# Stacking queries by DMA, splitting weights by expert and reordering units in the first element

## The chip, the cores and the metric

One core of a Trainium2 chip (trn2). The metric is the device time of the whole program in microseconds (us); a run that is profiled has also a span, from the first to the last instruction.

## The reference

Two layers over x of shape 4 x 512 x 128, each an attention and a feed-forward block with a residual and a layer norm behind it. Only the first attention is touched by the change; only the order of work that prepares the first feed-forward's weights is.

```python
# layer 0 attention: 16 query heads on 4 key heads, 8 wide, causal
q = x @ Wq + bq;  k = x @ Wk + bk;  v = x @ Wv + bv
attn = softmax(where(causal, (q / sqrt(8)) . k, -1e10));  out = attn . v
x = layernorm(x + (layernorm(out) * ln_g + ln_b) @ Wo + bo)
# layer 0 ffn: top 2 of 4 usable experts, 704 wide
x = layernorm(x + sum_e cw[e] * ((silu(x @ w1[e]) * (x @ w3[e])) @ w2[e]))
# layer 1: causal attention with 64-wide queries, then 128 -> 512 -> 128 with sin and relu
```

## The kernel before

The four batch elements are worked one after another, each of 512 tokens in four tiles of 128 (NT = 4). From element 1 on, layer 1 of the element before is woven into layer 0 of the present one; element 0 has nothing beside it. There is no planner: every engine has its own instruction list, written by hand, and semaphores join them. An engine that waits holds everything behind it on its own list.

**Exact scores.** q and k are kept as three bf16 parts each (`qparts`, `kparts`). A product with all nine pairs of parts needs them stacked over partitions: `qstack` and `kstack` hold 72 rows (9 terms x 8), and three more rows, 96 to 98, that hold the negated row maxima of the queries, again in three bf16 parts. From element 1 on the stacks are made by DMA through `q_scr` and `k_scr` in DRAM (`restack`, L427). In element 0 TensorE makes them (`stack_first`, L913): a matmul with a selection matrix for each head and part into PSUM, and one copy of ScalarE out of it (L766). STACK_FIRST lists ten such stacks: two for k, and two halves for each of the four q tiles.

**Maxima.** `scores_for_max` (L894) makes the scores of a group of heads in two PSUM banks, and VectorE's `maxima` (L1376, the reduce is L1381) takes the row maxima. There are 22 groups: two for tile 0, four for tile 1, eight each for tiles 2 and 3. Two pairs of banks alternate, so group j needs the maxima of group j - 2. Behind a tile's last group, `max_parts` (L1385, four small VectorE operations, L1389 to L1393, each waiting for the one before) splits the maxima into bf16 parts, `transpose_max` (L936) turns them into rows on TensorE, `max_rows` (L650) copies them on ScalarE, and SP moves them into the stack (`restack_max`, L446).

**Units.** `exact_unit` (L956) makes 1024 columns of scores for two key heads and one key block, with the maxima subtracted; `exps` (L659) takes the exponentials, and `values` (L985) multiplies by v. Tile 0 has the units 0 and 1, tile 1 has 2 to 5; in element 0 they all use the banks 5 and 6, one after the other, while tiles 2 and 3 are still being searched for maxima (`first_tiles`, L1177). Units from 6 on use the banks of the maxima and wait for the last of these. The buffer of the exponentials lies over the loaded expert weights, so the exponentials of unit 4 wait until GpSimd has used the weights w3, and those of unit 7 until it has used w1 (L664).

**Weights.** GpSimd starts the loads of w1 and w3 (L584), ScalarE rounds them to a high part (L774), GpSimd subtracts for the low part (L590): four pieces, two of 2560 and two of 256 elements a partition. SP loads the small weights first, f2 last among them, then waits for w1 and w3, then loads the down weights (L487) and the next element's x (L425), and only then serves the row transfers of the maxima. The counter of the small weights (f2 among them) is what GpSimd waits for ahead of the addition that makes `xres` (L547), and the next x load waits for that.

Of the kernel before, what the change touches and what calls it, by code (L numbers as in the profile page):

```python
# [39 lines left out]
P = 128  # L40
# [41 lines left out]
ROW_BANKS = (7, 4, 4, 5)  # L82
# [8 lines left out]
STACK_FIRST = [("k", 0, 0), ("k", 0, 1)] + [("q", t, half) for t in range(NT) for half in range(2)]  # L91
SIN_STACK, ROW_STACK, HI_STACK = 3, 5, (5, 5, 5, 6)
# [76 lines left out]
def build(nc, x, Wq0, bq0, Wk0, bk0, Wv0, bv0, ln_g, ln_b, Wo0, bo0, gate_w, w1, w2, w3,  # L169
          Wq1, Wk1, Wv1, fW1, fb1, theta, w_real, w_imag, fW2, fb2, out):  # L170
    ctx = ExitStack()
    with ctx:
# [113 lines left out]
        w_sel = sem("w_sel")  # L286
        pe_stack = sem("pe_stack")
# [129 lines left out]
        def _(sp):  # L417
# [62 lines left out]
            for half in range(2):  # L480
                load(wq1[:, half, :], Wq1)
                load(wk1[:, half, :], Wk1)
            load(f2[:], fW2.rearrange("(f p) d -> p f d", p=P))
# [27 lines left out]
        def _(pool):  # L511
# [76 lines left out]
            for n, (w, part) in enumerate(((1, 0), (1, 1), (0, 0), (0, 1))):  # L588
                pool.wait_ge(w_hi, n + 1)
                gp.tensor_tensor(up_parts(up_lo[w])[part], staged[w][part], up_parts(up_hi[w])[part].bitcast(FP32),  # L590
                                 ALU.subtract).then_inc(w_lo, 1)
# [33 lines left out]
        def _(act):  # L625
# [131 lines left out]
            for n, (which, t, half) in enumerate(STACK_FIRST):  # L757
# [13 lines left out]
                for i, (w, piece) in enumerate(highs):  # L771
                    if HI_STACK[i] == n:
                        act.wait_ge(w_up_in[w], 16)
                        sc.activation(up_parts(up_hi[w])[piece], staged[w][piece], ACT.Copy).then_inc(w_hi, 1)  # L774
                if n == ROW_STACK:
                    max_rows(0, 0)
            max_rows(0, 1)
# [3 lines left out]
            def element(b, more, back):  # L781
# [3 lines left out]
                for n in range(NQ):  # L785
                    exps(b, n)
                    if first(b) and n == 2:
                        max_rows(b, 2)
                    if first(b) and n == 7:
                        max_rows(b, 3)  # L790
                    if back and n == X1[1]:
                        qk1_out(prev)
                    if back and n == X1[2]:
                        v1_out(prev)
                    for k in range(NB1 - 1):
                        if back and A1[k] == n:
                            exp1(prev, k)
                    if n == Z_AT[0] + 1:
                        zT_out(b, 0)
# [58 lines left out]
        def _(pe):  # L858
# [54 lines left out]
            def stack_first(n):  # L913
# [8 lines left out]
                if n == ROW_STACK + 2:  # L922
                    pe.wait_ge(act_mrow, 1)
# [12 lines left out]
            def transpose_max(b, t=None):  # L936
                if first(b):
                    pe.wait_ge(dve_mrow, t + 1)
                    if t == 0:
                        pe.wait_ge(act_stack, ROW_STACK + 1)  # L940
                    elif t == 1:
                        pe.wait_ge(act_stack, len(STACK_FIRST) - 1)
# [42 lines left out]
            def values(b, n):  # L985
# [7 lines left out]
                if kb == t:  # L993
                    if t == 0:
                        pe.wait_ge(dve_part, 3 * b + 3)
                        if first(b):
                            pe.wait_ge(act_mrow, 1)
# [179 lines left out]
            def first_tiles():  # L1177
# [6 lines left out]
                for n in (4, 5):  # L1184
                    stack_first(n)
                pe.wait_ge(act_stack, 6)
                for j in TILE_GROUPS[1]:
                    scores_for_max(0, j)
                transpose_max(0, 0)
                for n in (6, 7, 8):  # L1190
                    stack_first(n)
                pe.wait_ge(act_stack, 8)
                for k, j in enumerate(TILE_GROUPS[2]):
                    scores_for_max(0, j)
                    if k == 1:
                        stack_first(9)
                        transpose_max(0, 1)
                    if k in (3, 5, 7):
                        exact_unit(0, (k - 3) // 2)
                pe.wait_ge(act_stack, 10)  # L1200
                for k, j in enumerate(TILE_GROUPS[3]):
                    scores_for_max(0, j)
                    if k == 0:
                        transpose_max(0, 2)
                    if k in (1, 3, 5):
                        exact_unit(0, 3 + (k - 1) // 2)
                    if k == 4:
                        values(0, 0)

            def element(b, more, back):  # L1210
# [15 lines left out]
                for n in range(FIRST_UNIT[2] if first(b) else 0, NQ):  # L1226
# [4 lines left out]
                    for step in range(1 if first(b) else 0, NS - 1):  # L1231
# [566 lines left out]
```

## Time and profile before

| | us |
|---|---|
| median of three runs | 548.14 (545.87 to 550.21) |
| profiled execution | 547.0 |
| its span | 545.3 |

| engine | busy us | share of the span |
|---|---|---|
| PE (TensorE) | 496.5 | 91% |
| DVE (VectorE) | 362.0 | 66% |
| ACT (ScalarE) | 246.0 | 45% |
| POOL (GpSimd) | 80.3 | 15% |

Busy time is a mean over stages with different limits. The stage of the change is the first 65 us of 545. SP's DMA issues are not counted as busy time of an engine. The share of full clock that TensorE was granted is given for stretches of the span.

### The profile page before, as it was taken

What the parts mean: (1) busy time and instruction counts of PE and PEld (TensorE: products, weight loads), DVE (VectorE), ACT (ScalarE), POOL (GpSimd) and SP (SyncE); (2) the same over time, 40 slices, a digit from 0 to 9 for tenths busy, and PEclk for the clock granted to TensorE, in tenths of its full rate; (3) what the DMA queues carried; (4) which work ended last, traced back from release to release, by engine and by line L of the source; (5) the groups of instructions that cost most, each with busy time, mean ns of one, the idle gap of its engine ahead of it and who ended that gap; (6) DMA issues with size and microseconds to landing.
All of it is one profiled execution on the core that took longest, in us unless ns stands there. A gap on an engine that the chain in (4) does not pass through costs nothing.

```text
span 545.3 us, 8582 instructions
## 1 busy us (share of the span) xinstructions
PE 496.5 (91%) x3369; PEld 367.1 (67%) x3369; DVE 362.0 (66%) x875; ACT 246.0 (45%) x382; POOL 80.3 (15%) x106
## 2 busy tenths in 40 slices
PE   7877898999999989999999889999999799989883
PEld 4663225889864467879854468879844578889673
DVE  5488747658965677668955668589856658514565
ACT  4673484440037746630058648420087457300343
POOL 7082132000002230000013130000023110000010
PEclk9997999999999989999999989999999899999999
DMA  4720001600000014010000033000000000000000
GB/s 106 267 64 2 3 1 37 128 1 2 1 4 1 1 37 111 0 40 1 2 3 1 1 79 66 1 21 1 5 0 1 1 2 1 0 20 2 0 1 19
DMA packets 13248, 14.11 MB, mean 26 GB/s; under 512 B 2465, under 2 KB 12136, under 8 KB 12992
## 3 DMA queue, kind: packets, MB, share of 16 engines
q1 hardware_dynamic: 12664, 10.68, 8.1%
q0 software_dynamic: 544, 2.88, 1.4%
q8 instruction: 26, 0.43, 0.3%
q14 instruction: 14, 0.11, 0.1%
HBM read 10.84 MB, written 2.52 MB: 25 GB/s over the span
## 4 chain that ended last, share of the span: by engine, by line
PE 66%; DVE 19%; issue 6%; ACT 6%; POOL 3%; POOLq 0%; DVEq 0%; ACTq 0%
PE ps L1073 12%; DVE negmax L1381 8%; PE ps L863 7%; PE ps L864 7%; PE ps L865 7%; PE ps L1007 6%; PE ps L981 5%; PE ps L909 4%; ACT hidT L669 3%; PE ps L905 2%; PE ps L1157 2%; POOL ln_s L564 2%; PE ps L1131 2%; PE ps L1090 1%; PE ps L892 1%
## 5 line engine op out<-in xcount | busy, mean ns | idle before, releaser
L1381 DVE TENSOR_REDUCE negmax<-ps 128x2 f32<-128x768 f32 (+3 forms) x88 | 97.6, 1126 | 19.1 <-PE ps L909 17.4
L669 ACT ACTIVATE hidT<-ps 128x1024 f32<-128x1024 f32 x80 | 78.9, 1029 | 50.1 <-PE ps L981 49.9
L1073 PE MATMUL ps<-down,hidT 128*128 128x128 f32 x768 | 97.8, 276 | 1.6 <-DVE hidT L1489 1.6
L1073 PEld LDWEIGHTS ps<-down,hidT 128*128 128x128 f32 x768 | 94.4, 191 | 3.3 <-DVE hidT L1489 2.0
L1489 DVE TENSOR_TENSOR hidT<-silu,ps 128x512 f32<-128x512 f32 x88 | 59.6, 685 | 43.4 <-PE ps L865 30.1
L564 POOL TENSOR_TENSOR ln_s<-ln_s,power 128x1 f32<-128x1 f32 (+2 forms) x36 | 26.8, 744 | 386.7 <-DVE ln_s L1328 309.3
L700 ACT ACTIVATE silu<-ps 128x512 f32<-128x512 f32 x88 | 52.1, 598 | 49.1 <-PE ps L865 48.9
L863 PE MATMUL ps<-x_hi,up_hi 128*128 128x512 f32 x176 | 71.3, 405 | 0.0
L864 PE MATMUL ps<-x_lo,up_hi 128*128 128x512 f32 x176 | 69.4, 394 | 0.0
L865 PE MATMUL ps<-x_hi,up_lo 128*128 128x512 f32 x176 | 69.3, 394 | 0.0
L909 PE MATMUL ps<-kstack,qstack 96*128 96x128 bf16 (+3 forms) x256 | 57.3, 304 | 0.0
L981 PE MATMUL ps<-qstack,kstack 128*128 128x512 bf16 x160 | 49.5, 384 | 3.8 <-ACT hidT L669 1.9
L905 PE MATMUL ps<-future_h,ident_h 128*128 128x128 bf16 (+2 forms) x176 | 43.6, 248 | 6.5 <-ACT qstack L766 2.2
L1007 PE MATMUL ps<-hidT,vext 128*32 128x512 f32 x320 | 40.8, 602 | 0.2 <-ACT hidT L669 0.2
L657 ACT ACTIVATE mparts<-ps 48x512 bf16<-48x512 f32 x3 | 1.8, 591 | 86.1 <-PE ps L952 86.1
L865 PEld LDWEIGHTS ps<-x_hi,up_lo 128*128 128x128 f32 x176 | 33.5, 190 | 7.3
L863 PEld LDWEIGHTS ps<-x_hi,up_hi 128*128 128x128 f32 x176 | 33.7, 191 | 6.9 <-DVE hidT L1489 0.3
L864 PEld LDWEIGHTS ps<-x_lo,up_hi 128*128 128x128 f32 x176 | 33.6, 191 | 6.4
L909 PEld LDWEIGHTS ps<-kstack,qstack 96*128 96x128 bf16 x256 | 24.1, 99 | 10.6 <-issue 1.0
L981 PEld LDWEIGHTS ps<-qstack,kstack 128*128 128x128 bf16 x160 | 13.5, 99 | 24.3 <-ACT hidT L669 13.0
L905 PEld LDWEIGHTS ps<-future_h,ident_h 128*128 128x128 bf16 x176 | 17.5, 100 | 12.2 <-DVE negmax L1381 5.6
L892 PE MATMUL ps<-ident 128*128 128x128 f32 x176 | 23.3, 286 | 0.0
(202 smaller groups left out, 715.3 us busy)
## 6 DMA issues: line engine op xcount, KB each, us to landing
qstack<-q_scr SPq DMA_DIRECT2D x9, 384.0 KB
hidT<-in_L_ffn_w POOLq DMA_DIRECT2D x2, 1408.0 KB, 10.0
down<-in_L_ffn_w SPq DMA_DIRECT2D x4, 320.0 KB, 3.7
q_scr<-qparts SPq DMA_DIRECT2D x9, 128.0 KB
xin<-in_L_attn_x SPq DMA_DIRECT2D x4, 256.0 KB, 4.6
out<-y SPq DMA_DIRECT2D x4, 256.0 KB, 2.3
kstack<-k_scr SPq DMA_DIRECT2D x27, 32.0 KB
f<-in_L_ffn_W SPq DMA_DIRECT2D x2, 256.0 KB, 7.8
```

The costliest lines, as they stand in the source:

```text
L669: sc.activation(probs[:, slot(n), :].rearrange("p (a n) -> p a n", a=2), ps[:, pair:pair + 2, :], ACT.Exp, scale=SCALE0).then_inc(act_exp, 1)
L700: sc.activation(silu[:, m % 3, :], ps[:, W1_BANKS[m], :], ACT.Silu).then_inc(act_silu, 1)
L863: mm(dst, hi, vhi, start=True, stop=False)
L864: mm(dst, hi, vlo, start=False, stop=False)
L865: return mm(dst, lo, vhi, start=False, stop=True)
L905: mm(bank[:, :, qt * P:n], ident_h[:], future_h[:, 0:hn, :], start=True, stop=False, skip_group_check=True)
L909: last = mm(bank[:, k, :], qstack[0:ROWS, h, cols(qt)], kstack[0:ROWS, h % H, 0:n], start=False, stop=True, skip_group_check=True)
L981: last = mm(bank, kstack[:, h, cols(kb)], qstack[:, h::H, cols(t)], start=not masked, stop=True, skip_group_check=True)
L1007: last = mm(ps[32 * h:32 * h + 32, PV_BANKS[t], :], vext[:, kb, h, :], probs[:, slot(2 * n + h // 2), h % 2 * S:(h % 2 + 1) * S], start=(k ...
L1073: last = mm(ps[:, DOWN_BANKS[t], cols(e)], hidT[:, EXPERT_TILES[e][j], cols(t)], down[:, e * (FULL + 1) + j, :], start=(e == 0 and j == 0) ...
L1381: ve.tensor_reduce(negmax[:, qt, h0:h0 + 2 * hn].rearrange("p (a h) -> p a h", a=2), ps[:, pair:pair + 2, 0:hn * n].rearrange("p a (h n) - ...
L1489: ve.tensor_tensor(hidT[:, m, :], silu[:, m % 3, :], ps[:, W3_BANKS[m], :], ALU.mult).then_inc(dve_hid, 1)
```

## The change

All of it is in element 0 and its preparations.

- The q stacks of tiles 2 and 3 no longer come from TensorE and ScalarE. SP stores columns 256 to 511 of each of the three parts to `q_scr` as soon as the part is there, waits for the three, loads them back three times, once for each group of 24 rows of the stack, and only then loads f2 and what follows. TensorE waits for these loads ahead of tile 2's groups.
- STACK_FIRST has six entries instead of ten. ScalarE's four weight copies, which stood behind the stacks 5 and 6, stand in one block behind all stacks and the first `max_rows`.
- GpSimd's four subtractions are split by expert: eight instructions of 640 and eight of 64 elements. The first waits for `dve_mrow` 2, that is for `max_parts` of tile 1.
- `transpose_max` of tile 0 comes ahead of tile 1's groups. In tile 2 the units 0, 1 and 2 follow the groups 1, 3 and 7 (before: 3, 5, 7) and `transpose_max` of tile 1 follows group 5 (before: 1). In tile 3 the units 3, 4 and 5 follow the groups 0, 2 and 4 (before: 1, 3, 5), `transpose_max` of tile 2 follows group 1 (before: 0), and the values steps 0, 1 and 2 follow the groups 3, 5 and 6. Before, step 0 followed group 4, and steps 1 and 2 came behind unit 7.
- ScalarE's copies of the maxima rows, and the banks of rows 0 and 1, follow this order.

```diff
-ROW_BANKS = (7, 4, 4, 5)
+ROW_BANKS = (4, 7, 4, 5)
-STACK_FIRST = [("k", 0, 0), ("k", 0, 1)] + [("q", t, half) for t in range(NT) for half in range(2)]
-SIN_STACK, ROW_STACK, HI_STACK = 3, 5, (5, 5, 5, 6)
+STACK_FIRST = [("k", 0, 0), ("k", 0, 1)] + [("q", t, half) for t in range(2) for half in range(2)]
+SIN_STACK = 3
@@ SP, behind the small weights and ahead of f2
+            late = slice(2 * P, 4 * P)
+            for a in range(PARTS):
+                if a < PARTS - 1:
+                    sp.wait_ge(act_part, 2 * a + 1)
+                else:
+                    sp.wait_ge(dve_qk, 1)
+                sp.dma_start(q_scr[a].rearrange("d h n -> h d n")[:, :, late],
+                             qparts[:, a, late]).then_inc(q_late_out, 16)
+            sp.wait_ge(q_late_out, 16 * PARTS)
+            sp.wait_ge(w_zero, 2)
+            sp.wait_ge(w_cleared, 1)
+            for c in range(PARTS):
+                sp.dma_start(qstack[PARTS * HD * c:PARTS * HD * (c + 1), :, late],
+                             q_scr.rearrange("a d h n -> (a d) h n")[:, :, late]).then_inc(q_late_in, 16)
             load(f2[:], fW2.rearrange("(f p) d -> p f d", p=P))
@@ GpSimd
                 pool.wait_ge(w_hi, n + 1)
-                gp.tensor_tensor(up_parts(up_lo[w])[part], staged[w][part], up_parts(up_hi[w])[part].bitcast(FP32),
-                                 ALU.subtract).then_inc(w_lo, 1)
+                if n == 0:
+                    pool.wait_ge(dve_mrow, 2)
+                low, raw, high = up_parts(up_lo[w])[part], staged[w][part], up_parts(up_hi[w])[part].bitcast(FP32)
+                for e in range(low.shape[1]):
+                    last = gp.tensor_tensor(low[:, e], raw[:, e], high[:, e], ALU.subtract)
+                last.then_inc(w_lo, 1)
@@ ScalarE, preparations
-                for i, (w, piece) in enumerate(highs):
-                    if HI_STACK[i] == n:
-                        act.wait_ge(w_up_in[w], 16)
-                        sc.activation(up_parts(up_hi[w])[piece], staged[w][piece], ACT.Copy).then_inc(w_hi, 1)
-                if n == ROW_STACK:
-                    max_rows(0, 0)
-            max_rows(0, 1)
+            max_rows(0, 0)
+            for w, piece in highs:
+                act.wait_ge(w_up_in[w], 16)
+                sc.activation(up_parts(up_hi[w])[piece], staged[w][piece], ACT.Copy).then_inc(w_hi, 1)
@@ ScalarE, element 0
-                    if first(b) and n == 2:
+                    if first(b) and n == 1:
+                        max_rows(b, 1)
+                    if first(b) and n == 3:
                         max_rows(b, 2)
@@ TensorE, transpose_max and values
-                    if t == 0:
-                        pe.wait_ge(act_stack, ROW_STACK + 1)
-                    elif t == 1:
-                        pe.wait_ge(act_stack, len(STACK_FIRST) - 1)
+                    if t < 2:
+                        pe.wait_ge(act_stack, len(STACK_FIRST) - 1 + t)
...
-                            pe.wait_ge(act_mrow, 1)
+                            pe.wait_ge(act_mrow, 2)
@@ TensorE, first_tiles
+                transpose_max(0, 0)
                 pe.wait_ge(act_stack, 6)
                 for j in TILE_GROUPS[1]:
                     scores_for_max(0, j)
-                transpose_max(0, 0)
-                for n in (6, 7, 8):
-                    stack_first(n)
-                pe.wait_ge(act_stack, 8)
+                pe.wait_ge(q_late_in, 16 * PARTS)
                 for k, j in enumerate(TILE_GROUPS[2]):
                     scores_for_max(0, j)
-                    if k == 1:
-                        stack_first(9)
+                    if k in (1, 3, 7):
+                        exact_unit(0, k // 2 if k < 7 else 2)
+                    if k == 5:
                         transpose_max(0, 1)
-                    if k in (3, 5, 7):
-                        exact_unit(0, (k - 3) // 2)
-                pe.wait_ge(act_stack, 10)
                 for k, j in enumerate(TILE_GROUPS[3]):
                     scores_for_max(0, j)
-                    if k == 0:
+                    if k == 1:
                         transpose_max(0, 2)
-                    if k in (1, 3, 5):
-                        exact_unit(0, 3 + (k - 1) // 2)
-                    if k == 4:
-                        values(0, 0)
+                    if k in (0, 2, 4):
+                        exact_unit(0, 3 + k // 2)
+                    if k in (3, 5, 6):
+                        values(0, (3, 5, 6).index(k))
@@ TensorE, element
-                    for step in range(1 if first(b) else 0, NS - 1):
+                    for step in range(3 if first(b) else 0, NS - 1):
```

## Rows read from the trace of the kernel before

**Rows 1.** Chain of waits in order of time: start us, us, engine, tile, line.

```profile
36.36 5.52 DVE nparts L1392
62.21 1.02 PE ps L981 x4
63.40 1.85 PE ps L1007 x16
```

**Rows 2.** Timeline of VectorE: start us, us, then engine, line, operation, out<-in.

```profile
13.58 0.69 DVE L1365 TENSOR_TENSOR qparts<-silu,qparts 128x512 bf16<-128x512 f32 x1
...
33.26 2.38 DVE L1389 CAST nparts<-negmax 128x16 bf16<-128x16 f32 x1
35.67 0.65 DVE L1390 TENSOR_TENSOR nrest<-negmax,nparts 128x16 f32<-128x16 f32 x1
36.36 5.51 DVE L1392 CAST nparts<-nrest 128x16 bf16<-128x16 f32 x1
41.90 0.65 DVE L1393 TENSOR_TENSOR nparts<-nrest,nparts 128x16 bf16<-128x16 f32 x1
42.47 1.81 DVE L1381 TENSOR_REDUCE negmax<-ps 128x2 f32<-128x768 f32 x2
...
47.97 3.68 DVE L1381 TENSOR_REDUCE negmax<-ps 128x2 f32<-128x768 f32 x4 [1.60 <-PE ps L909]
51.68 0.17 DVE L1389 CAST nparts<-negmax 128x16 bf16<-128x16 f32 x1
...
52.40 5.97 DVE L1381 TENSOR_REDUCE negmax<-ps 128x2 f32<-128x1024 f32 x5
58.58 3.49 DVE L1381 TENSOR_REDUCE negmax<-ps 128x2 f32<-128x1024 f32 x3 [0.21 <-PE ps L909]
...
63.80 0.69 DVE L1400 COPY uT<-ps 128x512 f32<-128x512 f32 x1
```

**Rows 3.** Timeline of GpSimd, the subtractions.

```profile
29.98 12.53 POOL L590 TENSOR_TENSOR up_lo<-hidT,up_hi 128x2560 fp32r<-128x2560 f32 x4 [6.07 <-ACT up_hi L774]
```

**Rows 4.** The same line by itself: duration ns min/median/max.

```profile
L590 POOL TENSOR_TENSOR up_lo<-hidT,up_hi x4: 735/3168/5623, 30.0 to 41.8; 128x2560 fp32r<-128x2560 f32 x2, 128x256 fp32r<-128x256 f32 x2
```

**Rows 5.** Stretches: length, busy of PE, PEld, DVE, ACT, POOL; PEclk, DMA, GB/s.

```profile
38.40:42.60 4.20, 0.00 (x0) 0.00 (x1) 4.17 (x3) 1.02 (x1) 4.11 (x2) 0.83 0.00 0
42.60:47.80 5.20, 4.63 (x18) 2.19 (x19) 3.50 (x4) 1.48 (x3) 1.26 (x1) 0.50 0.02 4
52.40:62.10 9.70, 7.56 (x45) 2.92 (x45) 9.32 (x10) 3.57 (x5) 0.00 (x0) 1.00 0.01 1
...
197.00:199.00 2.00, 0.78 (x5) 0.76 (x5) 1.70 (x5) 0.25 (x2) 1.74 (x3) 0.80 0.06 16
```

**Rows 6.** Timeline of ScalarE, the weight copies.

```profile
27.58 4.86 ACT L774 ACTIVATE up_hi<-hidT 128x2560 fp32r<-128x2560 f32 x3
```

**Rows 7.** Timeline of SP's queue: start us, us of issue.

```profile
10.34 0.43 SPq L419 DMA_DIRECT2D f<-in_L_ffn_W  x1
...
27.14 1.29 SPq L425 DMA_DIRECT2D xin<-in_L_attn_x  x1
...
64.95 1.77 SPq L451 DMA_DIRECT2D qstack<-mparts  x3
...
93.64 0.61 SPq L435 DMA_DIRECT2D k_scr<-kparts  x1
95.87 1.16 SPq L439 DMA_DIRECT2D qstack<-q_scr  x3
```

**Rows 8.** DMA issues: count, KB each, us to landing.

```profile
f<-in_L_ffn_W SPq DMA_DIRECT2D x1, 256.0 KB, 12.2
...
xin<-in_L_attn_x SPq DMA_DIRECT2D x1, 256.0 KB, 8.3
...
qstack<-mparts SPq DMA_DIRECT2D x12, 4.0 KB, 1.7
```

**Rows 9.** Stretch of the down weights' loads, columns as in rows 5.

```profile
24.00:27.00 3.00, 2.62 (x47) 2.46 (x45) 2.21 (x6) 2.32 (x4) 0.00 (x0) 1.00 0.84 241
```

More of the change, by code:

```diff
@@ L286, in build @@
         w_sel = sem("w_sel")
+        q_late_out = sem("q_late_out")
+        q_late_in = sem("q_late_in")
         pe_stack = sem("pe_stack")
@@ L921, in stack_first @@
                     pe.wait_ge(act_stack, n - 1)
-                if n == ROW_STACK + 2:
-                    pe.wait_ge(act_mrow, 1)
                 if which == "k":
@@ L996, in values @@
                         if first(b):
-                            pe.wait_ge(act_mrow, 1)
+                            pe.wait_ge(act_mrow, 2)
                         else:
```

## The prediction, made blind

> **What bounds the kernel now.** I read the page first: TensorE is busy 91% of the span, but it is the only engine near full over the whole, and the change touches only the first 65 us, where element 0 has no other element's work beside it. So the views of that stretch count. The chain of waits [rows 1] shows there that the end is not set by TensorE: it goes through VectorE's maxima and, between the maxima of tile 1 and of tile 2, through the four small operations that split the negated maxima into bf16 parts. The timeline of VectorE [rows 2] shows what is odd: a step of this kind on 128x16 elements takes 0.17 us (at 51.68), but after tile 1 the four take 2.38, 0.65, 5.51 and 0.65 us, from 33.26 to 42.55. GpSimd's row [rows 3] is the other half: its four subtractions that form the low parts of the up weights fill 29.98 to 42.51, and their durations, 5.62 us for 2560 elements a partition and 0.73 us for 256 [rows 4], put their ends at 35.6, 36.3, 41.9 and 42.5. VectorE's four steps end at 35.64, 36.32, 41.87 and 42.55: each waited for the whole GpSimd instruction that was running, and then the next GpSimd instruction went ahead. The maxima themselves, which read PSUM, kept their pace under the same subtractions. Behind this stall TensorE stood still from 38.4 to 42.6 and its clock fell: 0.50 of full, the 1.2 GHz level, from 42.6 to 47.8 [rows 5], in which VectorE got tile 2's groups late.
>
> **The change, part by part.** I follow VectorE, as every group of its maxima is back to back or waits for something named here.
>
> 1. Tile 1's parts. GpSimd now starts its subtractions only when these four steps are done, so they cost 4 x 0.18 = 0.7 us in place of 9.3: 8.6 us off. They end at 34.0. The gate costs nothing where it stands: TensorE and ScalarE wait for the subtractions only in the exponentials of units 4 and 7 and in the experts' phase, far behind.
>
> 2. Tile 2's maxima. Today they run from 42.47 to 51.65, 9.2 us. At their own pace (the four groups at 47.97 [rows 2]) eight take 8 x 0.92 = 7.4 us: 1.8 off, if TensorE delivers at full clock. Four stacks, 96 matmuls and four copies out of PSUM, leave TensorE and ScalarE. The four weight copies of ScalarE, 4.86 us for three of them [rows 6], now come in one block at about 28.0 to 33.2, ahead of the first exponential at 34.6; this is cover enough.
>
> 3. The stacks by DMA. They must land before TensorE opens tile 2 at 32.1 (VectorE misses them only from 33.6). The third part of q is ready at 14.3 (13.58 + 0.69 [rows 2]). Its way out shares the engines with the 2.8 MB of expert weights. The nearest rows bound it: 2.2 us from the issue to the next step for such a store alone (93.64 to 95.87 [rows 7]), 12.2 us for a 256 KB load of 512-byte rows issued at 10.3 among those weights [rows 7, 8]. That load landed when the weights did, about 22.5, and I take the same moment for the stores, since they too queue until the weights are through. Then three loads, 576 KB: three issues take 1.2 us [rows 7], and at the 241 GB/s of the down weights [rows 9] the bytes take 2.4 us, with 1.7 us of latency as for the small row transfers [rows 8]; together about 28. The upper row, 8.3 us for a 256 KB load among element 1's restack [rows 8], gives 32. Either is in time: cost 0, range 0 to 2.
>
> 4. What is behind them on SP. The f2 load, the eight down loads, the next x and the first row transfer of the maxima queue behind 576 + 256 KB. Today the x issue ends at 28.43 [rows 7]. If only issues count this becomes about 30; if the queue must drain at 241 GB/s, 32. Three row transfers, 1.77 us of issue [rows 7], and 1.7 us of landing then put the first maxima rows in the stack at 33.5 to 35.5; I take 35, as the 1.29 us of the x issue, against 0.43 for another load of 256 KB (at 10.34), shows a queue already full. Unit 0 needs them, and now stands in TensorE's list after the second group of tile 2, at 33.7. TensorE takes no other group meanwhile; VectorE's two groups last to 35.8, unit 0 takes 0.9 and the next group 0.5: 0.6 us lost. GpSimd's xres addition, which waits for f2, moves to about 28, beside maxima that it does not disturb. Tile 2 ends at 34.0 + 7.4 + 0.6 = 42.0.
>
> 5. Tile 2's parts. Here the subtractions are given back. From rows 4 a piece of 640 elements takes 0.19 + 640 x 2.12 ns = 1.55 us and one of 64 takes 0.33, so from 34.1 the first large four end at 40.3, the small four at 41.6, the second large four at 47.8. VectorE's steps, arriving at 42.0, each wait for one piece and end with the pieces at about 43.2, 44.7, 46.3 and 47.8. That is 5.8 us against 0.7 today. The end is steady: arriving anywhere from 41.6 to 43.1 ends at 47.8, so what point 4 loses is mostly hidden. Unit 2's wait for the second maxima row (transposed about 39.5, copied, and issued and landed as in point 4: some 43) holds TensorE, but under this same wait.
>
> 6. Tile 3. The maxima start at 47.8 instead of 52.40 and take 8 x 1.19 = 9.5 us [rows 2] to 57.3, against 62.07. Two steps of values move in between the groups: 2 x 0.93 us [rows 1] on top of TensorE's 7.56 of 9.70 us [rows 5]; but two groups and a unit are already done while VectorE stands in point 5, about 2 us, so VectorE remains last. Gain 4.8, which is 8.6 + 1.8 of the points 1 and 2, less 0.6 and 5.1 of the points 4 and 5, and 0.1 here.
>
> 7. Behind tile 3. The 1.85 us of values at 63.40 go. The transpose of the first output tile, today 65.25 - 62.07 = 3.2 us behind the last maximum, is then released by VectorE's copy, which ends 2.4 us behind it (63.80 + 0.69 [rows 2]): 0.7 off. From there on the order is unchanged.
>
> The sum is 4.8 + 0.7 = 5.5 us. I take 0.5 off for TensorE's clock, of which below: 5.0. The profiled execution took 547.0, so 542.0 on its scale; it lies 1.1 below the median 548.14, which becomes 543.1. I say 543.
>
> **TensorE's clock.** Between 40 and 49 TensorE has only some 3 us of work by points 4 and 5. Rows 5 have two kinds of evidence: a stand of 4.2 us was followed by the low level, and so was a stretch with 0.78 us of work in 2 (197 to 199, mean 0.80). If it falls near 48, a few us of tile 3 run at 1.2 GHz, where one group, a unit and a step of values (about 0.55 + 0.43 + 0.93 us) double and no longer fit into 1.19 us.
> The Trainium skill (TensorE: Matmul & The Clock Gate, A second HAM failure mode: psum-queue depth-cycling) says that frequent short idles between groups of matmuls can make the clock swing between its two levels, which speaks for the fall.
>
> **The rivals.** (a) VectorE slips through. If a step of VectorE is served before the next piece, or tile 2 ends before 41.3 among the small pieces, point 5 costs 1 to 4 us instead of 5.8: 538.5 to 541. For it: a GpSimd instruction must be dispatched 16 times now. Against: in rows 2 and 3 the next subtraction won all three times. Chance 0.13.
> (b) The clock falls in tile 3, or GpSimd does not let VectorE in between pieces (then point 5 ends with the last at 49.3), or the first row transfer is later than 37: each takes 1.5 to 3 us off the gain: 545 to 546.5. Chance 0.22, of which the clock has 0.12 by rows 5.
> (c) Slower: the stacks are late. If the stores take 12.2 us from 15.0 and the three loads follow one after the other at 8.3 us, they land at 52; tile 2 ends at 59.5, and tile 3, its parts now undisturbed, at 69.7, 7.6 behind today, of which 0.7 come back: 555. It decides only from a landing at about 45 (tile 3 then starts at 53), as the parts of tile 2 no longer meet GpSimd behind 50. Against: the load of 12.2 us ended when the weights did, and the down weights ran at 241 GB/s right behind them [rows 9]. Chance 0.04.
> (d) No difference, because some later wait gives the gain back (the first x tile, the down weights): these land at about 35, and are wanted only behind the last units of the element. Chance 0.03.
>
> **How the numbers follow.** My forecast has 0.58, with 540.5 to 545 as its own range. The range takes in (a) below and (b) above, with 1 us for the spread of the medians: 537.5 to 547.5; only (c) and the tails lie outside. Over 1% means 5.5 us, about what can be told from no change, and the forecast lies just inside: of its 0.58 I give 0.30 to faster. Faster 0.30 + 0.13 = 0.43; within 1% 0.28 + 0.22 + 0.03 = 0.53; slower 0.04.
>
> **What would show it.** The four steps after tile 1 at 0.17 us each (point 1); the first group of tile 2 at 34.0 and no clock fall before 40 (2); a wait of TensorE for the q transfers (3) or for the maxima rows ahead of unit 0 (4); steps after tile 2 of 1.2 to 1.5 us each, ending with GpSimd's pieces at 47.8 (5), which is the number I lean on most; the last maximum at 57.3 (6), and 2.5 us from there to the first output transpose (7). I would be wrong if the steps after tile 2 were short, or if TensorE's stands let the clock fall for long.

## The result, and the profile after

| | before | after |
|---|---|---|
| median of 20 executions each, us | 549.18 (544.39 to 553.32) | 545.69 (543.67 to 548.1) |
| profiled execution, us | 547.0 | 546.57 |
| its span, us | 545.3 | 544.6 |
| its mean granted clock of TensorE | 0.982 | 0.975 |

The ratio of the times is 0.9945, with a 95% interval of 0.9928 to 0.9962: faster by 0.55%, or 3.0 us (2.1 to 3.9). I had said 543.0 us and a gain of 5.0 us. The time lies in the range that I gave, but the gain was little more than half of the forecast.

The two profiled executions differ by 0.4 us only, and that is no measure of the change: before VectorE takes its first maximum, one execution is already 2.1 us behind the other. So I read the stage from two marks inside it. The timeline of VectorE of the kernel after (start us, us, operation), which answers [rows 2]:

```profile
25.30 2.35 DVE L1392 TENSOR_REDUCE negmax<-ps 128x8 f32<-128x1024 f32 x2 [8.24 <-PE ps L928]
...
35.94 0.18 DVE L1400 CAST nparts<-negmax 128x16 bf16<-128x16 f32 x1
...
36.56 0.17 DVE L1404 TENSOR_TENSOR nparts<-nrest,nparts 128x16 bf16<-128x16 f32 x1
36.66 1.81 DVE L1392 TENSOR_REDUCE negmax<-ps 128x2 f32<-128x768 f32 x2
39.14 1.82 DVE L1392 TENSOR_REDUCE negmax<-ps 128x2 f32<-128x768 f32 x2 [0.67 <-PE ps L928]
41.29 3.55 DVE L1392 TENSOR_REDUCE negmax<-ps 128x2 f32<-128x768 f32 x4 [0.33 <-PE ps L928]
44.88 0.65 DVE L1400 CAST nparts<-negmax 128x16 bf16<-128x16 f32 x1
45.56 1.46 DVE L1401 TENSOR_TENSOR nrest<-negmax,nparts 128x16 f32<-128x16 f32 x1
47.06 1.46 DVE L1403 CAST nparts<-nrest 128x16 bf16<-128x16 f32 x1
48.55 1.46 DVE L1404 TENSOR_TENSOR nparts<-nrest,nparts 128x16 bf16<-128x16 f32 x1
49.93 4.60 DVE L1392 TENSOR_REDUCE negmax<-ps 128x2 f32<-128x1024 f32 x4
54.74 2.36 DVE L1392 TENSOR_REDUCE negmax<-ps 128x2 f32<-128x1024 f32 x2 [0.21 <-PE ps L928]
57.38 1.22 DVE L1392 TENSOR_REDUCE negmax<-ps 128x2 f32<-128x1024 f32 x1 [0.28 <-PE ps L928]
59.03 1.23 DVE L1392 TENSOR_REDUCE negmax<-ps 128x2 f32<-128x1024 f32 x1 [0.43 <-PE ps L928]
```

Three things are to be seen. The four small steps behind tile 1, 9.3 us in [rows 2], take 0.8 us from first to last. The same four behind tile 2, 0.7 us before, take 5.1 us, and they step at GpSimd's pace: 16 pieces in 14.21 us. And in tile 3 there are three gaps that end with TensorE (PE), ahead of the fifth, the seventh and the eighth group: 10.33 us in all, 49.93 to 60.26, against 9.67 with a single gap of 0.21 in [rows 2]. GpSimd's timeline of the kernel after, against [rows 3]:

```profile
36.88 14.21 POOL L610 TENSOR_TENSOR up_lo<-hidT,up_hi 128x640 fp32r<-128x640 f32 x16 [4.48 <-DVE nparts L1404]
```

The chain of waits of the kernel after (start us, us, engine, tile, line) shows what leads to the first maxima rows:

```profile
14.61 8.91 DMA q_scr<-qparts
23.54 0.88 SPq L497
...
26.10 4.96 DMA f<-in_L_ffn_W
...
31.13 1.28 POOL xres L563
32.43 0.38 SPq L427
...
34.13 3.44 DMA qstack<-mparts
...
37.62 0.39 PE ps L995
```

The q stores land at 23.5, behind the expert weights; the f2 load follows the stack loads and lands at 31.06 (26.10 + 4.96); GpSimd makes xres; the next x load waits for that, and the rows stand behind the x load. Unit 0 waits for them until 37.62. The last of the three row transfers, issued at 34.13, takes 3.44 us to land, twice the 1.7 of [rows 8].

The chain follows the wait that ended last, but that wait was short. SP's queue (start us, us of issue) was busy with the down loads until 32.18, and of SP's waits (total us, times, longest us) the one for xres is 0.2 us:

```profile
31.65 0.53 SPq L508 DMA_DIRECT2D down<-in_L_ffn_w  x1
32.43 0.38 SPq L427 DMA_DIRECT2D xin<-in_L_attn_x  x1
SPq L427 <- POOL xres L563: 0.2, 1, 0.2
```

In a second execution of the kernel after (e11 below) SP did not wait for xres at all. So what set the time of the rows' issue is the length of SP's own list: three stack loads, f2, eight down loads and x, from 23.54 to 32.81.

The stretches of the kernel after (length, busy us of PE, PEld, DVE, ACT, POOL, then the granted clock, DMA share and GB/s), against [rows 5]:

```profile
18.00:22.00 4.00, 4.00 (x36) 3.57 (x35) 0.00 (x0) 2.12 (x3) 0.00 (x0) 0.57 0.83 325
32.00:36.00 4.00, 3.65 (x17) 1.86 (x18) 3.62 (x4) 3.57 (x5) 0.40 (x1) 0.57 1.14 278
...
45.80:49.20 3.40, 3.35 (x10) 1.10 (x9) 3.33 (x3) 1.02 (x1) 3.40 (x3) 0.51 0.00 0
60.30:65.30 5.00, 3.76 (x14) 1.83 (x15) 3.25 (x13) 2.79 (x4) 2.44 (x4) 0.76 0.01 2
```

TensorE was granted half its clock (the 1.2 GHz level) for most of 18 to 22, 32 to 36 and 46 to 49, and again behind 62. Before the third fall it had stood 1.39 us, waiting for the second maxima row until 45.18. In the kernel before the clock was 1.00 over 18 to 22 and 32 to 36.

### The profile page after: what moved, and what is told of

Read it like the earlier page. It is cut to its first block, busy times and chain, and to the rows that moved or that the text cites. A ratio compares the mean times of both kernels' runs of the same rounds, so it can differ in the third digit from the quotient of the medians.

```text
span 544.6 us, 8404 instructions
## 1 busy us (share of the span) xinstructions
PE 495.7 (91%) x3273; PEld 364.7 (67%) x3273; DVE 358.0 (66%) x875; ACT 241.8 (44%) x378; POOL 82.1 (15%) x118
## 4 chain that ended last, share of the span: by engine, by line
PE 64%; DVE 17%; issue 6%; ACT 6%; DMA 3%; POOL 3%; SPq 1%; POOLq 0%; DVEq 0%; ACTq 0%
PE ps L1088 12%; PE ps L882 7%; PE ps L884 7%; PE ps L883 7%; DVE negmax L1392 6%; PE ps L1022 6%; PE ps L996 5%; PE ps L928 4%; ACT hidT L689 3%; PE ps L1172 2%; PE ps L911 2%; PE ps L924 2%; PE ps L1146 2%; POOL ln_s L580 2%; DMA q_scr<-qparts 2%
## 5 line engine op out<-in xcount | busy, mean ns | idle before, releaser
L996 PE MATMUL ps<-qstack,kstack 128*128 128x512 bf16 x160 | 50.6, 392 | 3.5 <-ACT hidT L689 1.9
L884 PEld LDWEIGHTS ps<-x_hi,up_lo 128*128 128x128 f32 x176 | 33.3, 189 | 7.3
```

The source lines that it names most:

```text
L884: return mm(dst, lo, vhi, start=False, stop=True)
L996: last = mm(bank, kstack[:, h, cols(kb)], qstack[:, h::H, cols(t)], start=not masked, stop=True, skip_group_check=True)
```

## The stage in sections

An execution can start late, and it can lose time in later elements, which the change doesn't touch (the last column ranges over 2.2 us). This table takes both out. Its marks are the first maximum of tile 0, the end of tile 1's last maximum, the end of tile 3's last maximum, the first expert matmul (`up_hi`), and the end of the span; each cell is a difference of two starts or ends in that kernel's timeline. The second row for a kernel is a further profiled execution of it. "Stage" is the sum of the three middle columns.

| kernel | tile 0 starts at | to tile 1's end | to tile 3's end | to the experts | stage | experts to the end |
|---|---|---|---|---|---|---|
| before | 23.16 | 10.07 | 28.84 | 29.15 | 68.1 | 454.1 |
| before, e8 | 24.28 | 10.07 | 28.71 | 29.15 | 67.9 | 455.0 |
| after | 25.30 | 10.60 | 24.36 | 29.29 | 64.3 | 455.1 |
| after, e11 | 25.52 | 10.07 | 24.35 | 29.15 | 63.6 | 454.1 |
| e1 | 25.82 | 10.07 | 25.72 | 29.15 | 64.9 | 455.0 |
| e2 | 25.52 | 10.08 | 26.69 | 28.51 | 65.3 | 452.9 |
| e3 | 25.54 | 10.06 | 26.86 | 28.53 | 65.5 | 452.9 |
| e4 | 26.08 | 10.07 | 23.71 | 28.50 | 62.3 | 452.9 |
| e5 | 26.01 | 10.06 | 33.94 | 28.50 | 72.5 | 452.9 |
| e6 | 25.65 | 10.06 | 23.46 | 30.76 | 64.3 | 453.9 |
| e7 | 22.99 | 10.08 | 22.27 | 29.15 | 61.5 | 455.0 |
| e9 | 21.17 | 10.07 | 22.98 | 28.50 | 61.6 | 452.9 |
| e10 | 22.69 | 10.06 | 21.17 | 28.52 | 59.8 | 453.0 |
| e12 | 23.04 | 10.07 | 22.28 | 29.14 | 61.5 | 453.8 |

The stage of the change became shorter by 3.7 us in one pair of executions (68.0, the mean of before, less 64.3) and by 4.4 in the other.

## The experiments

My theory: the gain is GpSimd's wait alone, which ends the lock between its subtractions and VectorE's small steps; the DMA stacks and the new order bring little, since tile 2 now pays at the lock and tile 3 at TensorE. The rival: the order and the DMA stacks carry a share of their own, and what is missing is in the row transfers or in the clock.

**e1: GpSimd's part alone.** The kernel before with these lines only:

```diff
+                if n == 0:
+                    pool.wait_ge(dve_mrow, 2)
-                gp.tensor_tensor(up_parts(up_lo[w])[part], ..., ALU.subtract).then_inc(w_lo, 1)
...
+                for e in range(low.shape[1]):
+                    last = gp.tensor_tensor(low[:, e], raw[:, e], high[:, e], ALU.subtract)
+                last.then_inc(w_lo, 1)
```

> The kernel before with GpSimd's part of the change alone: the subtractions split by expert and started behind tile 1's parts; all ten stacks by TensorE, units as before. Lock theory (the gain of the change is the four steps after tile 1 that no longer wait for GpSimd): these steps take 0.7 us instead of 9.3, tile 2's maxima start near 36.5 when TensorE has made its stacks, tile 2's parts meet the pieces and end with them near 48, and the kernel is 3 to 4 us faster than before, as much as the whole change. Rival (the gain comes from TensorE freed of four stacks and from the moved units): within 1 us of before.

Measured: 545.47 us against 548.95, ratio 0.994 (0.9911 to 0.9968). That is the whole change's ratio of 0.9945, as the lock theory has it. Behind tile 1 the steps take 0.17 us each; tile 2 then waits 2.58 us for TensorE's stacks, and ends so late (47.73) that its four steps meet only the last pieces of GpSimd: 0.76, 1.46, 0.24, 0.24 us.

**e5: all but that part.** The kernel after with GpSimd's four whole subtractions and no wait, as before.

```diff
-                if n == 0:
-                    pool.wait_ge(dve_mrow, 2)
...
+                gp.tensor_tensor(up_parts(up_lo[w])[part], ..., ALU.subtract).then_inc(w_lo, 1)
```

> The changed kernel with GpSimd's part undone: four whole subtractions, each started as soon as its high part is there; stacks by DMA, weight copies in one block and new order of the units as changed. Lock theory: the subtractions lie at about 32 to 45 and tile 1's four steps wait for them again, 7 to 9 us; the gain of 3.0 us is gone, 0 to 3 us slower than before, since the first rows come late as well. Rival (the DMA stacks and the order carry the gain): 2 to 4 us faster than before.

Measured: 552.91 against 549.23, ratio 1.0046 (1.0013 to 1.0079): slower. VectorE's timeline of e5 has the lock back, step for step as in [rows 2]:

```profile
36.10 2.52 DVE L1396 CAST nparts<-negmax 128x16 bf16<-128x16 f32 x1
38.65 0.65 DVE L1397 TENSOR_TENSOR nrest<-negmax,nparts 128x16 f32<-128x16 f32 x1
39.34 5.50 DVE L1399 CAST nparts<-nrest 128x16 bf16<-128x16 f32 x1
44.87 0.65 DVE L1400 TENSOR_TENSOR nparts<-nrest,nparts 128x16 bf16<-128x16 f32 x1
...
57.79 1.23 DVE L1388 TENSOR_REDUCE negmax<-ps 128x2 f32<-128x1024 f32 x1 [2.48 <-PE ps L924]
60.79 3.49 DVE L1388 TENSOR_REDUCE negmax<-ps 128x2 f32<-128x1024 f32 x3 [1.78 <-PE ps L924]
```

and e5's stretches say why it is worse than before, not equal to it:

```profile
37.00:51.00 14.00, 6.45 (x23) 2.68 (x24) 12.04 (x9) 1.94 (x2) 9.70 (x5) 0.51 0.00 1
54.00:61.00 7.00, 6.15 (x19) 2.18 (x20) 2.61 (x7) 2.05 (x2) 0.00 (x0) 0.51 0.00 1
```

With the stacks gone TensorE has little to do under the lock. Its clock is low already at 38.04, behind a wait of 1.30 us for the first rows; it stands 6.51 us (4.2 in [rows 5]), stays at half clock for 14 us, is low again over 54 to 61, and VectorE waits 2.48 and 1.78 us for tile 3's first groups. Taking TensorE's work out of this stretch is worth nothing while VectorE is held. This run doesn't separate the DMA stacks from the new order, so which of the two makes the loss stays open.

**e2: a second wait.** The kernel after; the pieces of w1 wait for tile 2's parts.

```diff
-                if n == 0:
-                    pool.wait_ge(dve_mrow, 2)
+                if n in (0, 2):
+                    pool.wait_ge(dve_mrow, 2 + n // 2)
```

> The changed kernel with one more wait of GpSimd: the second half of the subtractions (w1) starts behind tile 2's parts (dve_mrow 3). Lock theory: tile 2's four steps, 5.1 us in the changed kernel, take 0.7; tile 3 starts near 46 instead of 49.9; 3 to 4 us faster than the changed kernel, 6 to 7 than before. Rival (tile 3 is held by TensorE's units and the row transfers as well): tile 3 starts later than 48 and the time is within 1 us of the changed kernel.

**e3: the first rows early.** The kernel after; SP sends tile 0's maxima rows directly behind f2.

```diff
             load(f2[:], fW2.rearrange("(f p) d -> p f d", p=P))
+            max_rows_in(0)
             sp.wait_ge(w_pool, Z_DOWN)
...
-                    for t in range(NT):
+                    for t in range(1, NT):
```

> The changed kernel with SP's first row transfers of the maxima ahead of the down weights and the next x, behind f2. Queue theory (unit 0 waited until 37.6 because f2, the xres addition, the x load and the rows follow one another on SP): the rows land near 33, unit 0 follows the second group of tile 2 at once, tile 2 ends near 42.5 instead of 44.8; but tile 2's parts still end with GpSimd's pieces, so 0 to 2 us faster than the changed kernel. Rival (the DMA engines, not SP's order, made them late): rows still near 37, time as the changed kernel.

**e4: both.** The edits of e2 and e3 together.

> The changed kernel with both: rows first on SP, and the second half of the subtractions behind tile 2's parts. If both theories hold the two gains add: tile 3 starts near 43.5, 5 to 6 us faster than the changed kernel, 8 to 9 than before. If TensorE's units set tile 3 then, it is no faster than with the second wait alone.

| | median us, before 548.95 | ratio | interval |
|---|---|---|---|
| e2 | 545.21 | 0.9939 | 0.9914 to 0.9964 |
| e3 | 545.27 | 0.9931 | 0.9907 to 0.9955 |
| e4 | 542.29 | 0.9867 | 0.9819 to 0.9915 |

Neither alone can be told from the change itself; together they give 7 us where it gives 3. In both e2 and e4 tile 3 starts later than I expected (50.07 against 46, and 47.64 against 43.5), and e2 gives 3.3 us over before where I had 6 to 7. The traces show the two conditions on tile 3's start. In e2 the steps behind tile 2 take 0.17 us each, but the rows are late, TensorE waits 2.00 us for them at 38.27, its clock falls, tile 2 takes 10.4 us, and tile 3's first groups wait for TensorE. In e3 the rows are issued at 30.24, unit 0 waits for nothing and tile 2 takes 7.4 us, but now its four steps meet four whole pieces, and the time won is paid back there. e3's timeline of VectorE:

```profile
36.35 3.54 DVE L1396 TENSOR_REDUCE negmax<-ps 128x2 f32<-128x768 f32 x4
40.19 3.55 DVE L1396 TENSOR_REDUCE negmax<-ps 128x2 f32<-128x768 f32 x4 [0.29 <-PE ps L932]
43.78 1.46 DVE L1404 CAST nparts<-negmax 128x16 bf16<-128x16 f32 x1
45.27 1.46 DVE L1405 TENSOR_TENSOR nrest<-negmax,nparts 128x16 f32<-128x16 f32 x1
46.77 1.46 DVE L1407 CAST nparts<-nrest 128x16 bf16<-128x16 f32 x1
48.26 1.45 DVE L1408 TENSOR_TENSOR nparts<-nrest,nparts 128x16 bf16<-128x16 f32 x1
```

e3 then loses more in tile 3, where the clock stood at 0.57 over 49 to 57 and one group waited 1.62 us for TensorE. e4 has neither cost and a new one. Its timeline of VectorE has it behind tile 2's last small step:

```profile
44.95 0.17 DVE L1408 TENSOR_TENSOR nparts<-nrest,nparts 128x16 bf16<-128x16 f32 x1
47.64 1.23 DVE L1396 TENSOR_REDUCE negmax<-ps 128x2 f32<-128x1024 f32 x1 [2.52 <-PE ps L932]
50.64 3.49 DVE L1396 TENSOR_REDUCE negmax<-ps 128x2 f32<-128x1024 f32 x3 [1.78 <-PE ps L932]
```

and its timeline of TensorE has the cause:

```profile
44.65 0.61 PE L999 MATMUL ps<-past_h,ident_h 128*128 128x512 bf16 x1 [1.42 <-DMA qstack<-mparts]
```

Unit 2 stands ahead of tile 3's first group, waits 1.42 us for the second maxima row, and runs at half clock: 0.61 us for a matmul that takes 0.39 in the kernel after (at 45.18). VectorE waits 4.3 us in all.

**e6: values back behind unit 7.** The kernel after with the values steps nearly where they stood before, one in tile 3 (behind group 5, before: 4) and two behind it.

```diff
-                    if k in (3, 5, 6):
-                        values(0, (3, 5, 6).index(k))
+                    if k == 5:
+                        values(0, 0)
...
-                    for step in range(3 if first(b) else 0, NS - 1):
+                    for step in range(1 if first(b) else 0, NS - 1):
```

> The changed kernel with the values steps 1 and 2 back behind unit 7, step 0 behind group 5. If tile 3's groups are held by TensorE's values steps (they took 10.3 us instead of 9.5, with gaps at the groups behind each step), tile 3 takes 9.5 to 9.8 here and 0.7 us comes back later as 1.85 us of values on the path: 0 to 1 us slower than the changed kernel. If the move is worth what I predicted (0.7 us and nothing lost in tile 3): 0.7 us slower. If it is worth nothing: within 0.3 us.

Measured: 545.68 against 549.23, ratio 0.9919 (0.989 to 0.9948), not to be told from the change. Tile 3 is faster as the theory of a full TensorE says: 9.44 us (49.73 to 59.17) without a gap but one of 0.21. Behind it the first output transpose comes 4.7 us behind the last maximum (63.89) instead of 2.47, as two values steps stand ahead of it again, and the granted clock over 60 to 66 was 0.72; the experts start 30.76 us behind tile 3's end. So two values steps between the groups cost 0.9 us in tile 3. What they save behind it can't be read here, as the clock was down; at full clock the last stretch takes 28.50 us with the new order (e2 to e5) against 29.15 with the old one, 0.65 less. The move is worth about nothing, which is what the times say too.

**e7 and e12: two waits on the kernel before.** e7 has the split and the waits of e2 and nothing else of the change; e12 has the two waits with the four subtractions whole.

```diff
             for n, (w, part) in enumerate(((1, 0), (1, 1), (0, 0), (0, 1))):
                 pool.wait_ge(w_hi, n + 1)
+                if n in (0, 2):
+                    pool.wait_ge(dve_mrow, 2 + n // 2)
                 gp.tensor_tensor(up_parts(up_lo[w])[part], ..., ALU.subtract).then_inc(w_lo, 1)
```

> The kernel before with GpSimd's subtractions split by expert, the first half behind tile 1's parts, the second half behind tile 2's parts. Lock theory: both groups of four steps take 0.7 us; 2 to 3 us faster than the same kernel with one gate, so 5 to 6 us faster than before, without any DMA stack. Rival (tile 3 is then set by TensorE's stacks and a fallen clock): as with one gate, 3 to 3.5 us faster than before.

> The kernel before with nothing but two waits of GpSimd: the first two subtractions, whole, behind tile 1's parts, the other two, whole, behind tile 2's parts. Theory: no group of four steps meets a subtraction, so splitting them is worth nothing; as the split ones with two gates, 5.5 to 9 us faster than before. Rival (whole subtractions still reach into tile 2's or tile 3's parts): 2 us or more slower than the split ones.

Measured: e7 541.61 against 549.23, ratio 0.9836 (0.9787 to 0.9885), 9.0 us (6.3 to 11.7); e12 541.75 against 549.4, ratio 0.989 (0.9847 to 0.9933), 6.0 us (3.7 to 8.4). Two lines added to the kernel before do at least as much as the whole change: e7's interval lies below the change's, e12's just touches it, and the stage is 61.5 us in both against 64.3 and 63.6. That is 6.5 us less than before, inside both intervals. GpSimd's timeline of e12 shows both pairs started by VectorE's last small step (`nparts`):

```profile
34.09 6.28 POOL L592 TENSOR_TENSOR up_lo<-hidT,up_hi 128x2560 fp32r<-128x2560 f32 x2 [8.84 <-DVE nparts L1395]
45.94 6.27 POOL L592 TENSOR_TENSOR up_lo<-hidT,up_hi 128x2560 fp32r<-128x2560 f32 x2 [5.57 <-DVE nparts L1395]
```

VectorE's timeline of e12 has no gap between tile 2's parts and tile 3:

```profile
36.53 1.82 DVE L1383 TENSOR_REDUCE negmax<-ps 128x2 f32<-128x768 f32 x2 [2.59 <-PE ps L911]
...
45.62 0.17 DVE L1395 TENSOR_TENSOR nparts<-nrest,nparts 128x16 bf16<-128x16 f32 x1
45.72 5.97 DVE L1383 TENSOR_REDUCE negmax<-ps 128x2 f32<-128x1024 f32 x5
51.90 3.49 DVE L1383 TENSOR_REDUCE negmax<-ps 128x2 f32<-128x1024 f32 x3 [0.21 <-PE ps L911]
```

The stage is as long as e7's, so with both waits in place the split is worth nothing. What is left there is the 2.59 us in which VectorE waits for TensorE's stacks; TensorE is 11.56 of 12 us busy over 33 to 45, at full clock.

**e8 and e11: the kernel before and the kernel after once more, one execution each.**

> The kernel before once more, for its profile. The profiled execution of before began tile 0's maxima at 23.2, every other profile so far at 25.3 to 26.1, with TensorE's first matmuls taking longer. If that is the start of most executions, this profile shows tile 0's maxima at about 25.5 and a time near 549, with tile 1's four steps again at 9 us; if the start belongs to the change, it is at 23.2 again.

> The changed kernel once more, for its profile. If the picture of the first profile is the usual one, unit 0 follows the first rows at 37 to 38.5, tile 2's four steps take 4.5 to 5.5 us and end with GpSimd's pieces, and tile 3's first maxima start at 49.5 to 50.5, whatever the start of tile 0.

Measured: e8 548.91 us (span 547.2), e11 544.9 us (span 543.2). Both repeat the section from tile 1 to tile 3 to within 0.13 us of their pair; the columns beside it differ by more. e8 starts tile 0 at 24.28, between the two cases that I had set out, so it decides for neither. e8 shows the lock once more (2.37, 0.65, 5.50, 0.65 us), e11 the pieces (0.82, 1.46, 1.46, 1.46). In e11 the clock was full over 60 to 65, and its first output transpose takes 0.66 us against 0.97 in the other.

**e9: work for TensorE in the gap.** e4 with 12 matmuls on nothing ahead of unit 2, where TensorE waits for the second rows.

```diff
+                    if k == 7:
+                        keep_clock(12, 4)
                     if k in (1, 3, 7):
                         exact_unit(0, k // 2 if k < 7 else 2)
```

> The changed kernel with rows first and two gates (as in the run with both), and twelve matmuls of the identity into the free bank 4 ahead of unit 2, where TensorE waited 1.4 us for the second maxima rows. Clock theory: in the run with both the low level from 44 to 50.5 made tile 3 start 2.5 us behind its parts and gave gaps of 1.8 us; with the wait filled the clock stays at full and the kernel is 1.5 to 3 us faster than with both, near 540. Rival (the rows' landing alone holds unit 2): within 0.7 us of the run with both.

**e10: unit 2 later.** e4 with unit 2 behind the first group of tile 3; the others move up behind it. ScalarE's copy of tile 2's rows and the third values step, which move too, are left out below.

```diff
-                    if k in (1, 3, 7):
-                        exact_unit(0, k // 2 if k < 7 else 2)
+                    if k in (1, 3):
+                        exact_unit(0, k // 2)
...
-                    if k in (0, 2, 4):
-                        exact_unit(0, 3 + k // 2)
-                    if k in (3, 5, 6):
-                        values(0, (3, 5, 6).index(k))
+                    if k in (0, 2, 3, 5):
+                        exact_unit(0, 2 + (0, 2, 3, 5).index(k))
+                    if k in (4, 6):
+                        values(0, (4, 6).index(k))
```

> The changed kernel with rows first and two gates, and unit 2 behind the first group of tile 3 instead of ahead of it (units 2, 3, 4, 5 behind groups 0, 2, 3, 5, values steps 0 and 1 behind groups 4 and 6, step 2 behind unit 7). Order theory: tile 3's maxima start right behind the parts of tile 2 (near 45) instead of 2.5 us behind them, since TensorE no longer waits for the second maxima rows ahead of the group; 1.5 to 3 us faster than with both. Rival (the fallen clock makes the gap): the gap moves behind the first group and the time is as with both.

Measured against 549.4: e9 540.58, ratio 0.9843 (0.98 to 0.9886); e10 539.68, ratio 0.9834 (0.9792 to 0.9875). Both beat the kernel after. Against e4 (0.9819 to 0.9915) the intervals overlap, so the times alone don't settle it; the stage is shorter than e4's by 0.7 us in e9 and 2.5 in e10. So e10 gives what the order theory had, and e9 no more than its rival. In e9 tile 3's first group waits 2.06 us, for the filling matmuls take 2.84 us themselves, but the clock stays full. Its stretch, with columns as above, with 1.00 as the clock:

```profile
38.00:49.30 11.30, 10.57 (x73) 6.11 (x73) 7.96 (x12) 3.39 (x5) 10.71 (x14) 1.00 0.02 4
```

In e10 VectorE's timeline has the first group of tile 3 waiting for nothing and the second 1.35 us, though unit 2 runs at half clock here too (0.55 over 41.0 to 44.5):

```profile
41.64 1.22 DVE L1396 TENSOR_REDUCE negmax<-ps 128x2 f32<-128x1024 f32 x1
44.20 3.71 DVE L1396 TENSOR_REDUCE negmax<-ps 128x2 f32<-128x1024 f32 x3 [1.35 <-PE ps L932]
```

## Why the prediction was right and where it was wrong

The mechanism was right, the lock that goes behind tile 1 and comes back behind tile 2, and the size of the gain was not. Two terms failed: what it costs to put values steps between tile 3's groups (point 6), which I had put at nothing, and what TensorE's clock costs (point 7 and below), which I had put at 0.5 us. A part of the miss stays open. Distances are from tile 1's last maximum, as the executions start at different times.

1. Tile 1's parts: 0.7 us forecast, 0.8 measured. Right; e5 shows that GpSimd's wait does it.
The Trainium skill (SBUF — State Buffer, Who interferes with whom) says that VectorE and GpSimd share one pair of ports under an exclusive lock: with VectorE in a two-port mode, which a cast can enter, whoever issues first gets the pair for the whole instruction and the other "fully blocks"; a VectorE instruction with two SBUF inputs contends with a GpSimd instruction that reads SBUF; and on trn2 a reduction never contends. The traces agree: e5's cast took 5.50 us, and the maxima kept their pace beside the subtractions (3.55 us for four groups at 41.29).
2. Tile 2's maxima: with the wait of point 4, 8.0 us forecast, 8.18 measured, and 8.01 in e11.
3. The stacks by DMA: in time, cost 0. The stores landed at 23.5 where I had 22.5. In e9, which starts earlier, TensorE waits 0.84 us for the loads until 30.71, 7.3 us behind their first issue where I had 5.5, so the margin is small.
4. The rows: forecast 1.7 us behind tile 1's end (35 against 33.3), measured 1.7 (37.6 against 35.9), and VectorE lost 0.67 us where I had 0.6. That is luck, as two misses of 2.6 us cancel. Tile 1's end came late by 2.1 us from the start of tile 0 and by 0.5 from the clock. The rows came late because the x issue ended at 32.81 where my upper value was 32, and because the last row took 3.44 us to land where I had 1.7. Part of rival (b) was a first row later than 37; it came at 37.6, without the 1.5 to 3 us that I had given it.
5. Tile 2's parts: 5.8 us at GpSimd's pace forecast, 5.1 measured, each step ending with a piece. Right in kind; the end is 14.1 us behind tile 1's end in place of 14.5, as a large and a small piece take 1.78 us together (14.21 / 8) and not 1.88.
6. Tile 3: 9.5 us with VectorE last was the forecast, 10.33 measured in both executions. Here the step failed, in its cover: I took two groups and a unit, made ahead while VectorE stood still, as cover for the values steps. TensorE can be only two groups ahead, as two pairs of banks alternate; the first four groups run back to back on that cover, and then the cover is used up: the last two groups come 1.65 us apart (57.38 to 59.03), where VectorE needs 1.23 and my own prices for a group and a values step already add up to 1.48. That is 0.8 us more than forecast, and e6 shows it by taking two of the three steps out (9.44).
7. Behind tile 3: the output transpose comes 2.47 us behind the last maximum, as forecast. Of the 0.65 us that the new order saves at full clock (28.50 in e2 to e5 against 29.15) nothing arrived in either execution of the kernel after (29.29 and 29.15): the clock fell to a mean of 0.61 over 64 to 67 in the one and of 0.62 over 85 to 88 in the other, where e4, with the same instructions there, kept 1.00. The old order kept 1.00 too, in both executions of before.

From tile 1's end to tile 3's end the sum nearly stands, 4.8 us forecast and 4.4 measured, but partly by luck: point 5 cost 0.7 us less than I had and point 6 cost 0.8 more. Moving the values steps was to bring 0.7 us; at full clock it costs 0.8 in tile 3 and saves 0.65 behind it. For TensorE's clock I allowed 0.5 us in one place. In the profiled execution it fell there and in three other places: ahead of tile 1's end it cost 0.5 us (10.60 against 10.07) and behind tile 3 0.8 (29.29 against 28.50), in e11 0.65 behind tile 3. So the stage gained 3.7 and 4.4 us in the two executions where I had 5.0.

The last step, from there to 3.0 us (2.1 to 3.9) over 20 executions, I cannot account for. The start of tile 0 may hold it: 23.16 and 24.28 before, 25.30 and 25.52 after. Of the 2.1 us between the two profiled executions 1.6 are once more the clock, at 18 to 22, where the 48 matmuls of tile 0's q stacks took 4.49 us against 2.87. But the start ranges from 21.17 to 26.08 over kernels that run the same code on TensorE up to there, and e1, with no change ahead of it, has 25.82. Two executions of a kernel don't tell a shift from that spread.

Of the rivals, (a) did not happen: no step behind tile 2 was served before the next piece. Of (b), the clock fell around 46 to 49 in one of the two executions, and tile 3 took 10.33 us in both, so there it cost nothing that can be seen; what it cost the stage came in other places, 0.65 to 1.3 us. (c), the late stacks, did not happen. The slower side of the change is real, though, in another place than I put it: e5 shows that all but GpSimd's part is a loss of 2.5 us (0.7 to 4.3) as long as the lock is there.

## What to carry to other kernels

When an engine's tiny steps take microseconds, lay their ends beside the ends of the other engine's instructions; if they match, order the two by a wait before anything else is rearranged, and repeat it at every place where the long instructions can meet the short ones, not only at the first. Here two waits gave 1.1 to 1.6%, a single wait with the split 0.6%, and the same with the whole rearrangement around it 0.55%. Where two causes hold one start, removing either shows nothing, so try them together before either is dismissed.

## What the runs showed of the hardware

- VectorE's cast and subtraction on 128x16 elements never took two steps between two of GpSimd's subtractions: one step for each instruction, whether these took 5.6 us (e5, e8) or 1.5 us (e3: 1.46, 1.46, 1.46, 1.45).
- TensorE's clock fell behind short stands. In e4 and in the kernel after, a wait of 1.4 us for the second rows, in a stretch with 2.5 us of work in 4.6 (41.6 to 46.2 of the kernel after), was followed by half clock, and in e4 the mean of the next 7 us was 0.52. In e6 and in e11, which is the kernel after once more, waits of 1.38 and 1.37 us at the same place, with as much work around them (2.53 and 2.54 us in 4.6), were followed by a clock that stayed at 1.00 over 44 to 49. I can't say from these runs what decides between the two.
- The last of three small row transfers took 3.44 us to land behind the queued loads, twice the 1.7 of [rows 8].
- The same code ahead of tile 0 ended up to 4.9 us apart between executions, and 60 small matmuls there took from 3.51 (before, after, e9) to 5.30 us (e4).
